# Joining the small blocks of a triangular inverse by 64-row products in opposite quarters of the TensorE array

## The chip, the cores and the metric

The kernel runs on one core of a Trainium2 chip. The metric is the device time of one execution in microseconds (us). The engines are named as in the profile: PE (TensorE's matrix products), PEld (its weight loads), DVE (VectorE), ACT (ScalarE), POOL (GpSimd) and SP (SyncE, which issues the DMAs).

## What is computed

The reference is one block of a network on an input of 8 sequences of 512 tokens with 256 features: half a feed-forward layer, an attention layer with a gated delta rule, and the other half of the feed-forward layer, each added to its input. The change lies in the attention layer, whose core is this recurrence over the tokens, for 16 heads of width 128:

```python
def step(St, inp):
    q_, k_, v_, a_, b_ = inp
    sk = jnp.einsum('bhij,bhj->bhi', St, k_)
    err = sk - v_
    Sn = a_[..., None, None] * St - b_[..., None, None] * err[..., None] * k_[..., None, :]
    o_ = jnp.einsum('bhij,bhj->bhi', Sn, q_)
    return (Sn, o_)
```

q, k and v come from projections (x @ Wq and so on) with a causal convolution of four taps; the output is normalised, gated and projected by Wo.

## The kernel before, in words

The recurrence is not run token by token. A sequence is cut into 4 chunks of 128 tokens, and 4 heads are worked on together (`U = 4`), so there are 4 head groups x 8 sequences x 4 chunks = 128 steps (`STEPS`). In one step the errors of a chunk's 128 tokens are the solution of a unit triangular system of 128 rows for each of the 4 heads. The kernel builds an approximate inverse of that system in float16 and corrects the solution once.

The inverse is built by joining blocks. `first_inverse` (L3074) gives the inverse of blocks of 2 rows. Then six levels, `LEVELS = [2, 4, 8, 16, 32, 64]`, join two neighbouring blocks of `mb` rows into one of `2 * mb`. A level of step `t` is four pieces of work, one after the other:

1. `level_a` (PE, L3098): for each head `u`, the system matrix `am16` (stationary, 128x128) times the 64 columns of the inverse so far (`t16`) that belong to even blocks. The result, 64 columns for each head, goes to the first half of a PSUM bank.
2. `level` on DVE (L1681): multiplies that by a mask of 0 and -1, which keeps the blocks that the level needs, and writes `y16`.
3. `level_b` (PE, L3110 and L3112): for each head two products of 64 columns, which give the new columns of the inverse (`t16`) and of its transpose (`tt16`). The last level (mb = 64) needs L3112 alone.
4. `level` on ACT (L2468; L2462 for the last level): copies both halves of the bank into `t16` and `tt16`.

For the first five levels all the blocks that a level joins lie inside rows 0 to 63 or inside rows 64 to 127: what a 128-row product adds outside these two diagonal quarters is zero or is taken away by the mask. The last level joins the two quarters.

Two steps are in work at a time (`par = t % 2`), each with its own PSUM bank. The order of all work on each engine is written out by hand: `step(s)` (L3278) lists the calls on PE for one step, and mixes levels of steps s, s - 1 and s - 2 with the projections of later steps (`project`, L3274), `gram_k` and `gram_q` (L3036 to L3038), the state update (L3191 to L3193), `state_k` (L3138), the output product (L3245) and others. The first and last steps are written out one by one. The engines wait for each other by semaphores: PE at the head of each call, for the engine that made its operand.

Two other forms of product use a part of the array, both in the first phase: `decay_products` (L865) has a stationary operand of 128 rows and 32 columns and streams 512 columns, and `strengths_turned` (L875) one of 32 rows and 128 columns in float32. They run in 8 groups each, before 240 us.

Of the kernel before, what the change touches and what calls it, by code (L numbers as in the profile page):

```python
# [16 lines left out]
P = 128  # L17
# [12 lines left out]
NL = len(LEVELS)  # L30
# [31 lines left out]
def halves(ap, m, which):  # L62

    return ap.rearrange("p (b two m) -> p b two m", two=2, m=m)[:, :, which, :]
# [913 lines left out]
def attention_phase(ctx, nc, y_out, stream, z16, kit, mem, bank, first, scratch, w):  # L978
# [7 lines left out]
    PJ, LEV, RHS, TURN, OUT, SUM = (0, 1), (2, 3), 4, 5, 6, 7  # L986

    def units(b):
        return bank[b][:, :].rearrange("p (u c) -> p u c", u=U)

    ident, ident16, mask0t, masks, y16, diag = (kit[k] for k in
                                                ("ident", "ident16", "mask0t", "masks", "y16", "diag"))
# [3 lines left out]
    rows, wide, narrow, solve = (mem[k] for k in ("rows", "wide", "narrow", "solve"))  # L996
# [4 lines left out]
    t16, tt16 = (inv[:, 0, 0], inv[:, 1, 0]), (inv[:, 0, 1], inv[:, 1, 1])  # L1001
    am16 = wide[:, 1, 0:U * C].bitcast(F16).rearrange("p (a u c) -> p a u c", a=2, u=U)
# [17 lines left out]
        pe="gram0 gram1 l0 y0 y1 t0 t1 vt kz w0 aw corr ot o upd wo pj0 pj1 pj2 pj3",  # L1020
# [47 lines left out]
    def known(t):  # L1068

        return 0 <= t < STEPS  # L1070
# [1955 lines left out]
    def _(pe):  # L3026
        first_gate, first_up, first_down, decay_products, strengths_turned, first_turned = first_tensor(pe)

        half = U * C // 2

        def at_half(b, o, u):
            return bank[b][:, o + u * C // 2:o + (u + 1) * C // 2]

        def pair_products(dst, a, b, u):

            pe.matmul(dst, a[:, 0, u], b[:, 0, u], start=True, stop=False)  # L3036
            pe.matmul(dst, a[:, 0, u], b[:, 1, u], start=False, stop=False)  # L3037
            return pe.matmul(dst, a[:, 1, u], b[:, 0, u], start=False, stop=True)  # L3038

        def gram_k(t):  # L3040

            if not known(t):
                return
            if t == 0:
                pe.wait_ge(ready["made"], CONSTANTS)
                pe.wait_ge(ready["bases"], NL)
                for b in range(2):
                    pe.wait_ge(ready[f"rows{b}"], KT * (B - b))
                    pe.wait_ge(ready[f"low{b}"], KT * (B - b))
            n, c = divmod(t, NC)  # L3050
            pe.wait_ge(m["pool_kl"], t + 1)
            if known(t - 3):
                need(pe, m["act_oa"], t - 2)
            elif known(t - 1):
                need(pe, m["dve_mix"], t)
            else:
                need(pe, m["dve_at"], t)
            for u in range(U):
                mm = pair_products(units(TURN)[:, u], k16, k16, u)
            mm.then_inc(m["pe_gram0"], 1)  # L3060

        def gram_q(t):

            if not known(t):
                return
            n, c = divmod(t, NC)
            pe.wait_ge(m["pool_kl"], t + 1)
            pe.wait_ge(m["pool_ql"], t + 1)
            need(pe, m["dve_at"], t + 1)
            for u in range(U):  # L3070
                mm = pair_products(units(TURN)[:, u], k16, q16, u)
            mm.then_inc(m["pe_gram1"], 1)
# [15 lines left out]
        def level_a(t, j):  # L3088

            if not known(t):  # L3090
                return
            par, mb = t % 2, LEVELS[j]
            if j == 0:
                pe.wait_ge(m["act_t0"], t + 1)
            else:
                pe.wait_ge(m[f"act_lev{par}"], NL * (t // 2) + j)
            for u in range(U):
                mm = pe.matmul(at_half(LEV[par], 0, u), am16[:, par, u], halves(t16[par][:, u], mb, 0),  # L3098
                               start=True, stop=True)
            mm.then_inc(m[f"pe_y{par}"], 1)  # L3100

        def level_b(t, j):

            if not known(t):
                return
            par, mb = t % 2, LEVELS[j]
            pe.wait_ge(m[f"dve_y{par}"], NL * (t // 2) + j + 1)
            for u in range(U):
                if j < NL - 1:
                    pe.matmul(at_half(LEV[par], 0, u), tt16[par][:, u], halves(y16[:, j, u], mb, 0),  # L3110
                              start=True, stop=True)
                mm = pe.matmul(at_half(LEV[par], half, u), y16[:, j, u], halves(tt16[par][:, u], mb, 1),  # L3112
                               start=True, stop=True)
            mm.then_inc(m[f"pe_t{par}"], 1)

        def v_turned(t):
# [161 lines left out]
        def step(s):  # L3278
            project(s + 1, 2, 2)
            level_b(s - 1, 0)  # L3280
            update(s - 3)
            project(s + 1, 3, 0)
            level_b(s - 2, 4)
            project(s + 1, 3, 1)
            project(s + 1, 3, 2)
            level_a(s - 1, 1)
            level_a(s - 2, 5)
            state_k(s - 2)
            output(s - 4)
            level_b(s - 2, 5)  # L3290
            level_b(s - 1, 1)
            out_turned(s - 3)
            project(s + 2, 0, 0)
            level_a(s - 1, 2)
            first_solution(s - 2)
            project(s + 2, 0, 1)
# [813 lines left out]
```

## Time and profile before

| what | value |
|---|---|
| median of two timed runs | 2321.89 us (2321.43 to 2322.35) |
| span of the profiled execution, first to last instruction | 2320.9 us |
| the timed median less that span | 1.0 us |
| instructions profiled | 66735 |
| PE busy in that span | 2229.9 us, 25520 products |
| DVE, ACT, POOL busy | 1986.9, 2048.7, 2020.6 us |
| mean granted TensorE clock | 0.992 of full speed |

The span and the busy times are of one profiled execution. A product's length in the profile runs from its start to a modelled end, and products are pipelined, so several overlap: the distance from one start to the next tells what a product costs PE, and the length does not. The first phase (feed-forward) fills the span to about 200 us, the 128 steps of attention run from there to about 2190 us, and the last feed-forward layer overlaps their end.

### The profile page before, as it was taken

Reading aid. Unit: us, or ns where it says so; the run is one execution under the profiler, and the core shown is the slowest. Engines: PE = TensorE matmul, PEld = TensorE weight load, DVE = VectorE, ACT = ScalarE, POOL = GpSimd, SP = SyncE. Lnnn points to the kernel's source line nnn. Section 1 sums busy time; section 2 is a strip of 40 time slices with the busy share of each in tenths; the row PEclk is TensorE's granted clock in tenths of the full one; section 3 lists DMA queues with packets and bytes.
Section 4 is the critical chain, followed back from the end, with each engine's and each line's share of the span. In section 5 each row is a group of like instructions: output and inputs, shape, how many; then the busy total and the mean of one; then the engine's idle time right before and its main releaser. Section 6 shows DMA issues by size and latency. Waiting matters only on the chain.

```text
span 2320.9 us, 66735 instructions
## 1 busy us (share of the span) xinstructions
PE 2229.9 (96%) x25520; PEld 1660.0 (72%) x25520; DVE 1986.9 (86%) x4283; ACT 2048.7 (88%) x4148; POOL 2020.6 (87%) x2159
## 2 busy tenths in 40 slices
PE   4999999999999899999998999999999999999999
PEld 2555677777777677777776777777767777777765
DVE  8889888889888788888898988888888888888644
ACT  3886899999999899999998999999989999988765
POOL 4875789999999799999998999999998999989875
PEclk8999999999999999999999999999999999999999
DMA  5342122222222122222222211222322231222001
GB/s 140 120 154 70 45 47 47 47 42 44 43 75 56 47 47 48 48 47 48 52 68 53 46 43 44 48 48 47 81 50 43 47 67 41 46 47 47 13 28 46
DMA packets 174236, 128.93 MB, mean 56 GB/s; under 512 B 122848, under 2 KB 135136, under 8 KB 173792
## 3 DMA queue, kind: packets, MB, share of 16 engines
q1 hardware_dynamic: 173920, 124.66, 23.4%
q8 instruction: 205, 3.36, 0.6%
q14 instruction: 111, 0.91, 0.1%
HBM read 85.69 MB, written 13.77 MB: 43 GB/s over the span
## 4 chain that ended last, share of the span: by engine, by line
PE 74%; DVE 5%; POOL 4%; ACT 3%; issue 1%; DMA 0%; SPq 0%; ACTq 0%; POOLq 0%
PE bank L3274 24%; PE bank L3245 7%; PE bank L3098 4%; PE bank L3138 4%; PE bank L3208 3%; PE bank L3343 3%; PE bank L3209 3%; PE bank L3112 3%; DVE k_rows L1749 3%; PE bank L3110 3%; PE bank L3222 2%; PE bank L3036 2%; PE bank L3038 2%; PE bank L3037 2%; PE bank L3381 2%; PE bank L3128 2%
## 5 line engine op out<-in xcount | busy, mean ns | idle before, releaser
L1749 DVE SCALAR_TENSOR_TENSOR k_rows<-bank,k_prm,k_rows 128x509 f32<-128x509 f32 (+2 forms) x1152 | 841.4, 738 | 9.1 <-ACT k_rows L2359 4.5
L3274 PE MATMUL bank<-k_z,k_kqv 128*128 128x512 f16 x2304 | 645.1, 379 | 18.9 <-DVE k_rows L1749 18.6
L2468 ACT ACTIVATE k_wide<-bank 128x512 f16<-128x512 f32 x640 | 374.2, 596 | 43.2 <-PE bank L3112 39.6
L1681 DVE TENSOR_TENSOR k_y<-bank,k_masks 128x256 f16<-128x256 f32 x768 | 315.5, 414 | 71.2 <-PE bank L3098 70.4
L2359 ACT ACTIVATE k_rows<-bank,k_prm 128x512 f32<-128x512 f32 x384 | 297.9, 776 | 28.1 <-PE bank L3274 26.6
L3098 PEld LDWEIGHTS bank<-k_wide 128*128 128x128 f16 x3072 | 154.7, 97 | 152.7 <-ACT k_wide L2468 72.6
L3112 PE MATMUL bank<-k_wide,k_y 128*128 128x64 f16 x3072 | 257.2, 193 | 0.8 <-DVE k_y L1681 0.8
L3110 PE MATMUL bank<-k_y,k_wide 128*128 128x64 f16 x2560 | 236.4, 193 | 5.2 <-DVE k_y L1681 4.9
L1251 POOL TENSOR_TENSOR k_wide<-k_solve,k_ident 128x512 f16<-128x512 f32 x128 | 163.9, 1281 | 83.9 <-DVE k_solve L1660 81.3
L3274 PEld LDWEIGHTS bank<-k_z,k_kqv 128*128 128x128 f16 x2304 | 176.5, 98 | 79.0 <-DVE k_rows L1749 21.8
L3110 PEld LDWEIGHTS bank<-k_y,k_wide 128*128 128x128 f16 x2560 | 191.9, 98 | 56.6 <-DVE k_y L1681 39.9
L2369 ACT ACTIVATE k_rows<-k_rows 128x512 f32<-128x512 f32 x384 | 229.4, 624 | 0.8 <-DVE k_rows L1749 0.8
L3112 PEld LDWEIGHTS bank<-k_wide,k_y 128*128 128x128 f16 x3072 | 203.5, 98 | 22.0 <-DVE k_y L1681 0.9
L3274 PE MATMUL bank<-k_z,k_gate 128*128 128x512 f16 x768 | 214.6, 379 | 0.0
L3245 PE MATMUL bank<-k_wo,k_solve 128*128 128x256 f16 x1536 | 192.5, 276 | 16.4 <-DMA k_wo<-weight_pairs 16.4
L3098 PE MATMUL bank<-k_wide 128*128 128x64 f16 x3072 | 200.4, 193 | 5.2 <-ACT k_wide L2468 3.3
L2492 ACT ACTIVATE k_narrow<-bank,a_shift,a_rstd 128x128 f32<-128x128 f32 x512 | 192.1, 459 | 2.5 <-POOL a_shift L1330 2.5
L1357 POOL TENSOR_TENSOR k_narrow<-k_narrow,k_rows 128x512 f32<-128x512 f32 x128 | 163.5, 1277 | 34.5 <-ACT k_narrow L2502 33.8
L3209 PE MATMUL bank<-k_solve,k_wide 128*128 128x128 f32 x1024 | 184.9, 277 | 1.8 <-DVE k_solve L1698 1.7
L3245 PEld LDWEIGHTS bank<-k_wo,k_solve 128*128 128x128 f16 x1536 | 149.2, 99 | 34.9 <-DMA k_wo<-weight_pairs 17.0
L1718 DVE BATCH_NORM_STATS2 a_bn<-bank 128x6 f32<-128x128 f32 x512 | 112.9, 282 | 67.3 <-PE bank L3209 67.2
L1651 DVE TENSOR_TENSOR_SCAN a_prod<-a_decay,k_diag 128x516 f32<-128x516 f32 x128 | 158.5, 1238 | 0.5 <-issue 0.2
(176 smaller groups left out, 6857.8 us busy)
## 6 DMA issues: line engine op xcount, KB each, us to landing
a_decay<-decay_rows SPq DMA_DIRECT2D x128, 258.0 KB, 4.3
k_solve<-cumulative_rows SPq DMA_DIRECT2D x96, 258.0 KB, 4.0
weight_pairs<-k_wide SPq DMA_DIRECT2D x15, 512.0 KB, 3.0
k_kqv<-weight_pairs SPq DMA_DIRECT2D x9, 512.0 KB, 4.0
stream<-in_L_attn_x SPq DMA_DIRECT2D x8, 512.0 KB, 7.5
out<-stream SPq DMA_DIRECT2D x7, 512.0 KB, 2.9
k_rows<-in_L_attn_Wk SPq DMA_DIRECT2D x4, 512.0 KB, 4.6
k_rows<-in_L_attn_Wq SPq DMA_DIRECT2D x4, 512.0 KB, 5.1
```

What stands on the lines that cost most here:

```text
L1681: nc.vector.tensor_tensor(even(y16[:, j], mb), bank[LEV[par]][:, 0:U * C // 2].rearrange("p (u b m) -> p u b m", u=U, m=mb), masks[:, j].r ...
L1749: nc.vector.scalar_tensor_tensor(out=dst[:, d:S], in0=bank[PJ[j % 2]][:, 0:S - d], scalar=prm[:, i, U * (n // B) + j, TAPS - 1 - d:TAPS - ...
L2359: nc.scalar.activation((kb, qb, vb)[i][:, n % 2, j], bank[PJ[j % 2]][:, :], ACT.Identity, bias=prm[:, i, h, TAPS:], scale=prm[:, i, h, TAP ...
L2369: nc.scalar.activation(dst, dst, ACT.Silu).then_inc(m[f"act_silu{j}"], 1)
L2468: nc.scalar.activation(both, bank[LEV[par]][:, :].rearrange("p (two b m) -> p two b m", two=2, m=mb), ACT.Copy).then_inc(m[f"act_lev{par}" ...
L2492: ins = nc.scalar.activation(on[:, u], bank[OUT][:, u * D:(u + 1) * D], ACT.Identity, bias=shift[:, u:u + 1], scale=rstd[:, u:u + 1])
L3098: mm = pe.matmul(at_half(LEV[par], 0, u), am16[:, par, u], halves(t16[par][:, u], mb, 0), start=True, stop=True)
L3110: pe.matmul(at_half(LEV[par], 0, u), tt16[par][:, u], halves(y16[:, j, u], mb, 0), start=True, stop=True)
L3112: mm = pe.matmul(at_half(LEV[par], half, u), y16[:, j, u], halves(tt16[par][:, u], mb, 1), start=True, stop=True)
L3209: mm = pe.matmul(units(OUT)[:, u], mix[:, t % 2, u], wv[:, u], start=not c, stop=True)
L3245: mm = pe.matmul(bank[SUM][:, 0:H], o[:, u], wo16[:, wh, u], start=(u == 0 and wh == 0 and o is oh), stop=(u == U - 1 and wh == 1))
L3274: mm = pe.matmul(bank[PJ[j % 2]][:, :], wt, z16[:, zh, k, cols], start=(x == 0), stop=(x == 5))
```

## The change

For the levels that join blocks of 2 to 32 rows (`j < NL - 1`), each product of 128 rows is replaced by two products of 64 rows, one with rows and output partitions 0 to 63, one with 64 to 127. Each has a stationary operand of 64x64 and streams the same 64 columns on its own 64 rows. The last level keeps its products of 128 rows. Waits, semaphores and the work on DVE, ACT, POOL and SP are the same.

```diff
--- before.py
+++ after.py
@@ -3031,6 +3031,10 @@
         def at_half(b, o, u):
             return bank[b][:, o + u * C // 2:o + (u + 1) * C // 2]
 
+        def blocks_of(j):
+
+            return (slice(0, P),) if j == NL - 1 else (slice(0, P // 2), slice(P // 2, P))
+
         def pair_products(dst, a, b, u):
 
             pe.matmul(dst, a[:, 0, u], b[:, 0, u], start=True, stop=False)
@@ -3095,8 +3099,9 @@
             else:
                 pe.wait_ge(m[f"act_lev{par}"], NL * (t // 2) + j)
             for u in range(U):
-                mm = pe.matmul(at_half(LEV[par], 0, u), am16[:, par, u], halves(t16[par][:, u], mb, 0),
-                               start=True, stop=True)
+                for rows in blocks_of(j):
+                    mm = pe.matmul(at_half(LEV[par], 0, u)[rows], am16[rows, par, u, rows],
+                                   halves(t16[par][rows, u], mb, 0), start=True, stop=True)
             mm.then_inc(m[f"pe_y{par}"], 1)
 
         def level_b(t, j):
@@ -3106,11 +3111,12 @@
             par, mb = t % 2, LEVELS[j]
             pe.wait_ge(m[f"dve_y{par}"], NL * (t // 2) + j + 1)
             for u in range(U):
-                if j < NL - 1:
-                    pe.matmul(at_half(LEV[par], 0, u), tt16[par][:, u], halves(y16[:, j, u], mb, 0),
-                              start=True, stop=True)
-                mm = pe.matmul(at_half(LEV[par], half, u), y16[:, j, u], halves(tt16[par][:, u], mb, 1),
-                               start=True, stop=True)
+                for rows in blocks_of(j):
+                    if j < NL - 1:
+                        pe.matmul(at_half(LEV[par], 0, u)[rows], tt16[par][rows, u, rows],
+                                  halves(y16[rows, j, u], mb, 0), start=True, stop=True)
+                    mm = pe.matmul(at_half(LEV[par], half, u)[rows], y16[rows, j, u, rows],
+                                   halves(tt16[par][rows, u], mb, 1), start=True, stop=True)
             mm.then_inc(m[f"pe_t{par}"], 1)
 
         def v_turned(t):
```

In the changed kernel the lines behind L3033 are shifted: `level_a` is L3103 there, `level_b` L3116 and L3118, `project` L3280, `gram_q` L3040 to L3042, `state_k` L3144, the output product L3251. Counted over the whole program, L3103 has 5120 products of 64x64 and 512 of 128 rows, L3116 has 5120 of 64x64, L3118 has 5120 of 64x64 and 512 of 128 rows; before, L3098 and L3112 had 3072 each and L3110 2560. A change between products of 64x64 and others comes 2520 times in PE's order, so there are 1260 stretches of 64x64 products.

PE's order in a step of the middle of the program, from the end of `gram_q` over two calls of `level_a` to the start of a `level_b`, before (the last number of a row is how many stand in a row; the form is that of the output):

```order
L3038 MATMUL bank<-a_q,a_k 128x128
L3098 MATMUL bank<-k_wide 128x64 x4
L3274 MATMUL bank<-k_z,k_kqv 128x512 x2
L3098 MATMUL bank<-k_wide 128x64 x4
L3274 MATMUL bank<-k_z,k_kqv 128x512 x2
L3110 MATMUL bank<-k_y,k_wide 128x64
L3112 MATMUL bank<-k_wide,k_y 128x64
```

The same place in the changed kernel:

```order
L3042 MATMUL bank<-a_q,a_k 128x128
L3103 MATMUL bank<-k_wide 64x64 x8
L3280 MATMUL bank<-k_z,k_kqv 128x512 x2
L3103 MATMUL bank<-k_wide 64x64 x8
L3280 MATMUL bank<-k_z,k_kqv 128x512 x2
L3116 MATMUL bank<-k_y,k_wide 64x64
L3118 MATMUL bank<-k_wide,k_y 64x64
```

Each run of four products of 128 rows has become a run of eight of 64 rows, at the same place between the same neighbours, and in `level_b` the pair L3116, L3118 comes first for rows 0 to 63, then for rows 64 to 127.

PE's order where a middle level and the last level of two steps stand next to each other, then `state_k`, the output product and a `level_b` of the last level ahead of one of a middle level, before:

```order
L3274 MATMUL bank<-k_z,k_kqv 128x512 x4
L3098 MATMUL bank<-k_wide 128x64 x8
L3138 MATMUL bank<-k_narrow 128x128 x4
L3245 MATMUL bank<-k_wo,k_solve 128x256 x12
L3112 MATMUL bank<-k_wide,k_y 128x64 x4
L3110 MATMUL bank<-k_y,k_wide 128x64
L3112 MATMUL bank<-k_wide,k_y 128x64
```

The same place in the changed kernel:

```order
L3280 MATMUL bank<-k_z,k_kqv 128x512 x4
L3103 MATMUL bank<-k_wide 64x64 x8
L3103 MATMUL bank<-k_wide 128x64 x4
L3144 MATMUL bank<-k_narrow 128x128 x4
L3251 MATMUL bank<-k_wo,k_solve 128x256 x12
L3118 MATMUL bank<-k_wide,k_y 128x64 x4
L3116 MATMUL bank<-k_y,k_wide 64x64
L3118 MATMUL bank<-k_wide,k_y 64x64
```

The eight products of `level_a` before were four of a middle level and four of the last level; now the middle level has eight of 64 rows and the last level keeps its four of 128. The order of the calls has not moved.

## Rows read from the trace of the kernel before

**Rows 1.** The page: busy time, share of the span, instructions, by engine

```profile
PE 2229.9 (96%) x25520; PEld 1660.0 (72%) x25520; DVE 1986.9 (86%) x4283; ACT 2048.7 (88%) x4148; POOL 2020.6 (87%) x2159
```

**Rows 2.** The page: the chain that ended last, shares by engine and line

```profile
PE 74%; DVE 5%; POOL 4%; ACT 3%; issue 1%; DMA 0%; SPq 0%; ACTq 0%; POOLq 0%
PE bank L3274 24%; PE bank L3245 7%; PE bank L3098 4%; PE bank L3138 4%; PE bank L3208 3%; PE bank L3343 3%; PE bank L3209 3%; PE bank L3112 3%; DVE k_rows L1749 3%; PE bank L3110 3%; PE bank L3222 2%; PE bank L3036 2%; PE bank L3038 2%; PE bank L3037 2%; PE bank L3381 2%; PE bank L3128 2%
```

**Rows 3.** Busy time in four stretches of attention, with granted clock (PEclk)

```profile
core 0: us, PE busy (x) PEld busy (x) DVE busy (x) ACT busy (x) POOL busy (x), PEclk, DMA share, GB/s
240.00:700.00 460.00, 451.08 (x5586) 346.68 (x5585) 414.31 (x901) 432.10 (x892) 421.20 (x444) 1.00 0.24 49
700.00:1200.00 500.00, 489.79 (x6057) 377.29 (x6054) 444.72 (x977) 468.11 (x966) 461.65 (x484) 0.99 0.23 52
1200.00:1700.00 500.00, 489.96 (x6055) 377.92 (x6052) 443.02 (x969) 468.35 (x965) 461.48 (x482) 0.99 0.23 50
1700.00:2200.00 500.00, 482.66 (x5849) 367.76 (x5846) 424.24 (x952) 453.16 (x939) 449.22 (x483) 0.99 0.22 45
```

**Rows 4.** PE's waits: us in total, times, longest us

```profile
PE bank L3274 <- DVE k_rows L1749: 18.6, 33, 1.8
PE bank L3245 <- DMA k_wo<-weight_pairs: 16.4, 3, 5.7
PE bank L3110 <- DVE k_y L1681: 4.9, 9, 1.0
PE bank L3098 <- ACT k_wide L2468: 3.3, 8, 0.7
```

**Rows 5.** PE's groups by form: count | busy us, mean ns | idle

```profile
L3112 PE MATMUL bank<-k_wide,k_y 128*128 128x64 f16 x3072 | 257.2, 193 | 0.8 <-DVE k_y L1681 0.8
L3110 PE MATMUL bank<-k_y,k_wide 128*128 128x64 f16 x2560 | 236.4, 193 | 5.2 <-DVE k_y L1681 4.9
L3098 PE MATMUL bank<-k_wide 128*128 128x64 f16 x3072 | 200.4, 193 | 5.2 <-ACT k_wide L2468 3.3 <-ACT k_wide L2451 0.9
```

**Rows 6.** Timeline of PE near 1003 us: start us, length us

```profile
1003.28 0.59 PE L3274 MATMUL bank<-k_z,k_kqv 128*128 128x512 f16 x2
1003.71 0.19 PE L3110 MATMUL bank<-k_y,k_wide 128*128 128x64 f16 x1
1003.74 0.19 PE L3112 MATMUL bank<-k_wide,k_y 128*128 128x64 f16 x1
...
1003.95 1.03 PE L3274 MATMUL bank<-k_z,k_kqv 128*128 128x512 f16 x4
```

**Rows 7.** Timeline of PE around the two narrow forms, 229.9 to 239 us

```profile
229.92 0.29 PE L3098 MATMUL bank<-k_wide 128*128 128x64 f16 x4 [0.58 <-ACT k_wide L2468]
230.14 1.47 PE L865 MATMUL bank<-k_z,k_rows 128*32 128x512 f16 x6
231.54 0.61 PE L3274 MATMUL bank<-k_z,k_gate 128*128 128x512 f16 x2
...
237.40 0.59 PE L3274 MATMUL bank<-k_z,k_kqv 128*128 128x512 f16 x2
237.92 1.07 PE L875 MATMUL bank<-k_rows 32*128 32x32 f32 x8
238.93 0.29 PE L3098 MATMUL bank<-k_wide 128*128 128x64 f16 x4
```

**Rows 8.** Timeline of PE's weight loads after a wait, 255 us

```profile
254.97 0.10 PEld L3110 LDWEIGHTS bank<-k_y,k_wide 128*128 128x128 f16 x1 [1.16 <-DVE k_y L1681]
254.98 0.10 PEld L3112 LDWEIGHTS bank<-k_wide,k_y 128*128 128x128 f16 x1
255.01 0.10 PEld L3110 LDWEIGHTS bank<-k_y,k_wide 128*128 128x128 f16 x1
```

**Rows 9.** All engines' waits: who waits for the levels' products

```profile
DVE k_y L1681 <- PE bank L3098: 70.4, 110, 2.9
ACT k_wide L2468 <- PE bank L3112: 39.6, 105, 1.6
```

## The prediction

> **What bounds the kernel now.** I began with the page's busy times: PE stands at 96% of the span, the three others at 86 to 88% [rows 1]. A length on PE runs to a modelled end, so 96% alone proves little; the reader is to see that the chain that ended last says the same, with 74% of it on PE and no other engine over 5%, spread over all of PE's lines [rows 2]. Third, the stretches of attention: from 240 to 2200 us PE is busy for all but 8.9, 10.2, 10.0 and 17.3 us, 46 us together, while DVE, ACT and POOL are each idle for some 5 to 15% of it [rows 3]. The granted clock is 0.99 to 1.00 there, the upper of its two levels, 2.4 GHz. Fourth, what ends PE's idle time: 18.6 us DVE's convolution behind a projection, 16.4 us the load of output weights (three times), and only 4.9 and 3.3 us the levels' partners on DVE and ACT [rows 4]. So PE runs nearly back to back for 90% of the time, and what is added to PE's own stream lengthens the kernel almost one for one. The other engines wait for PE at the levels (DVE 70.4 us, ACT 39.6 us [rows 9]); a longer PE lets them wait more, which costs nothing.
>
> **What a level's product costs PE now.** The mean length of 193 ns [rows 5] is not the cost. Between the start of the first L3110 and the start of the projection behind the eight products lie 1003.95 - 1003.71 = 0.24 us [rows 6], which is 0.029 to 0.030 us a product; two products of 512 columns in front of them take 1003.71 - 1003.28 = 0.43, or 0.216 each. I use 0.029. A level without the last is then 4 x 0.029 in `level_a` and 8 x 0.029 in `level_b`, 0.35 us; there are 5 x 128 = 640 of these.
>
> **The change, term 1: going in and out of the narrow form.** The trace has 8 groups each of two forms that use part of the array, and one place shows both edges [rows 7]. Four products L3098 start at 229.92 and should be through after 4 x 0.029 = 0.116 us, yet the first product of 32 columns starts 0.22 us behind: 0.104 us lost. Its six products should last 6 x 0.216 = 1.296 us, yet the next product of the full array starts 1.40 us behind: 0.104 us lost again. The form with 32 rows does the same on entry: 237.92 - 237.40 = 0.52 us for two products of 0.216, 0.09 us lost. No releaser is named at these places and PE has work queued. So an excursion costs 0.208 us. The change makes 1260 excursions (2520 changes of form in PE's order, 10 a step). If the diagonal quarters behave as these two forms do, that is 1260 x 0.208 = 262 us. No row shows a form of 64x64. From both sides: nothing, if a change between halves and whole needs no break at all, and 262 us; above that only if such a change were dearer than the two measured ones, of which nothing shows a sign. I take 262, as two different forms (narrow in columns, narrow in rows) agree within 0.02 us.
>
> The Trainium skill, TensorEngine Tiling (Array Packing), section Tiling Modes, says that changing the tiling mode, other than changing the tile within one mode, drains the engine. The trace agrees at both forms, with the 0.10 us above as its price. The sum would be the same by it, but it speaks against the first end of the bounds, a change at no cost.
>
> **Term 2: twice as many products.** 7680 products are added (2560 on each of the three lines), and each still streams the same 64 columns, so one product alone is not shorter. They can only be saved by running the two quarters at once. The lower end is full overlap of each pair: no more time than before, 0. A gain below nothing is excluded as far as the rows go: the 32-column form still takes 0.216 us for its 512 columns once it is under way (1.40 us for six, less the edge), so a narrower product does not stream faster. The upper end is no overlap: 12 more products of 0.029 in each of 640 levels, 12 x 0.029 x 640 = 223 us. Between them I go by the distance at which PE can start work when its inputs are there: two weight loads with their products in between start 254.97 and 254.98, 0.01 to 0.02 us apart (0.015), before the array itself sets 0.03 [rows 8]. In `level_a` the order is quarter A, quarter B, A, B, so a pair starts at 0 and 0.015 and the next pair at 0.030: as before. In `level_b` it is A, A, B, B: the second A waits 0.029 for the first, then B starts 0.015 later, its second 0.029 later still, and the next head 0.015 after that: 0.088 us for a head where 0.058 stood, 4 x 0.030 = 0.12 us a level. 640 x 0.12 = 77 us. I take 77, which is nearer to the lower end because two quarters share neither rows nor output partitions.
>
> The Trainium skill, TensorE: Matmul & The Clock Gate, Part 3, reports that products in different tiles of the array start some 4 ns apart and overlap. By that a head of `level_b` would be 0.066 us and the term an estimated 20 us. No row here shows two products overlap in this way.
>
> **Term 3: what the stretching absorbs.** The 46 us in which PE idles between 240 and 2200 us [rows 3] shrink when PE is later and its partners are not. The 16.4 us of the weight load are a wait for a transfer that follows PE's own last use, and stay [rows 4]. The rest, 46 - 16 = 30 us, I take as gone; bounds are 0 and 46.
>
> **The sum**, on the profiled execution: 2320.9 + 262 + 77 - 30 = 2630 us of span; the timed median lies 1.0 us above the span, so 2631 us, 13% slower. Waits and semaphores are the same, the other engines' orders do not move, and behind each changed product stand the same neighbours, so no wait is added. The two products of a quarter write the bank that DVE and ACT read after the last one, as before. A fall of the clock is left out: 0.99 to 1.00 was granted through all that is there now [rows 3].
>
> **Rivals.**
>
> Quarters one after the other, with the edges as above. For it: the trace shows no two products that start nearer than 0.029 us, and two quarters write the same bank. Against it: separate rows, separate output partitions. Time: term 2 at its upper end, 2321.9 + 262 + 223 - 30 = 2777 us. The Trainium skill, TensorEngine Tiling (Array Packing), section Instruction Overhead, bears on it: each product has an overhead of some 60 cycles, so a product of 1 column lasts as long as one of 60, and a factor should not be taken from a dimension that is already small. If that holds across quarters too, 64 columns are too few for an overlap to gain anything, which is this rival's time.
>
> No break at the edges, quarters one after the other. For it: both quarters of a pair together are the whole array in rows and columns, and the two measured forms are not of this shape. Against it: both measured forms pay, in either direction. Time: 2321.9 + 223 - 30 = 2515 us.
>
> The other side, not slower: no break at the edges and full overlap of the pairs. Then nothing is added to PE, and a product over 64 rows may hand its result to DVE and ACT a little earlier, which could end the short waits of 4.9 and 3.3 us [rows 4]: about 2314 us. It turns on the excursion's price: with full overlap and 30 us absorbed, the kernel stays within 2% (46 us) only if an excursion costs less than (46 + 30) / 1260 = 0.06 us, where the measured forms have 0.2.
>
> That the change does not do what it says is not one: PE's order has 15360 products of 64x64 where 7680 of the full array stood.
>
> **How the numbers follow.** I give the forecast 58%, the quarters in a row 27%, free edges with quarters in a row 8%, free edges with overlap 5%, and 2% to other things. The forecast's own range is 2554 (term 2 at 0) to 2661 (nothing absorbed). The range of 2510 to 2790 takes in the second case and the third, and leaves out the fourth and what lies above. What a measurement of this kernel can tell from no change is about 2%. Faster by over 2% needs a saving on PE that nothing here offers: 2%. Within 2% is the fourth case in the main: 5%. Slower by over 2% holds the rest: 93%.
>
> **What would show each step right or wrong.** In the profile after, PE's timeline at a `level_a` between projections: the first 64x64 product 0.10 us later than its neighbour's columns explain, and the next projection 0.10 us late again; if these gaps are missing, term 1 is wrong. In a run of eight L3103, starts in pairs, with the whole run 0.12 us, speak for overlap, 0.23 us for the first rival; a `level_b` should last 0.35 us (0.23 at full overlap, 0.46 in a row). PE's idle rows for DVE and ACT should shrink and the waits of DVE and ACT for PE grow, with the busy times of DVE and ACT as they were. The prediction is wrong altogether if PE is no longer the chain's main part, or if the time stays under 2500 us.

## The result, and the profile after

The changed kernel takes 2582.75 us, median of two runs (2582.62 to 2582.88), against 2321.89: the ratio is 1.112, 95% interval 1.110 to 1.114. It is 261 us slower. The forecast was 2631 us in a range of 2510 to 2790, so direction and range held, and the loss came out 48 us smaller than forecast. The profiled execution spans 2581.2 us at a mean granted clock of 0.994.

The page of the kernel after, its busy times (they answer to [rows 1]) and the chain that ended last ([rows 2]):

```profile
PE 2502.7 (97%) x33200; PEld 1734.5 (67%) x33200; DVE 2099.6 (81%) x4283; ACT 2106.2 (82%) x4148; POOL 2089.9 (81%) x2159
...
PE 72%; DVE 9%; ACT 3%; issue 3%; POOL 1%; DMA 0%; SPq 0%; DVEq 0%; ACTq 0%; POOLq 0%
```

PE has 33200 - 25520 = 7680 products more, as counted, and is still the chain's main part. Its idle rows and the levels' waits on the other engines, kernel after, the whole span (answers to [rows 4, 9]):

```profile
PE bank L3251 <- DMA k_wo<-weight_pairs: 10.9, 3, 3.9
PE bank L3280 <- DVE k_rows L1749: 10.6, 32, 1.8
...
PE bank L3116 <- DVE k_y L1681: 4.3, 9, 1.0
...
PE bank L3103 <- ACT k_wide L2468: 2.7, 7, 0.7
```

```profile
DVE k_y L1681 <- PE bank L3103: 122.8, 175, 3.4
...
ACT k_wide L2468 <- PE bank L3118: 103.2, 203, 1.9
```

The two engines at the levels now wait 226 us for PE instead of 110, and their instructions did not get fewer: they were held up by PE, and not the other way.

Where the time went is read from PE's timeline. An excursion is one stretch of cut products, with a change of form at either end. Kernel after, from the end of `gram_q` over two calls of `level_a` and one of `level_b` to the next projection (answers to [rows 6, 7]; a row with x8 or x2 merges products that start one after the other):

```profile
1001.91 0.22 PE L3042 MATMUL bank<-a_q,a_k 128*128 128x128 f16 x1
1002.06 0.31 PE L3103 MATMUL bank<-k_wide 64*64 64x64 f16 x8
1002.30 0.60 PE L3280 MATMUL bank<-k_z,k_gate 128*128 128x512 f16 x2
1002.84 0.31 PE L3103 MATMUL bank<-k_wide 64*64 64x64 f16 x8
1003.08 0.60 PE L3280 MATMUL bank<-k_z,k_gate 128*128 128x512 f16 x2
1003.62 0.22 PE L3116 MATMUL bank<-k_y,k_wide 64*64 64x64 f16 x2
1003.67 0.20 PE L3118 MATMUL bank<-k_wide,k_y 64*64 64x64 f16 x2
1003.70 0.20 PE L3116 MATMUL bank<-k_y,k_wide 64*64 64x64 f16 x2
1003.73 0.20 PE L3118 MATMUL bank<-k_wide,k_y 64*64 64x64 f16 x2
1003.77 0.20 PE L3116 MATMUL bank<-k_y,k_wide 64*64 64x64 f16 x2
1003.80 0.20 PE L3118 MATMUL bank<-k_wide,k_y 64*64 64x64 f16 x2
1003.83 0.20 PE L3116 MATMUL bank<-k_y,k_wide 64*64 64x64 f16 x2
1003.86 0.20 PE L3118 MATMUL bank<-k_wide,k_y 64*64 64x64 f16 x2
1003.99 0.39 PE L3280 MATMUL bank<-k_z,k_gate 128*128 128x512 f16 x1
```

The reader is to see four things in the starts.

- Two projections that need 2 x 0.216 = 0.43 us are followed by the next 64x64 product after 1002.84 - 1002.30 = 0.54 and 1003.62 - 1003.08 = 0.54 us. So 0.11 us is lost on these ways in, including some 0.01 by which the first projection after a change of form is longer.
- On the way out of `level_b` the projection starts 1003.99 - 1003.86 = 0.13 us behind the last pair, where 0.03 is the distance inside the form: 0.10 us is lost.
- Eight products of `level_a` take 1002.30 - 1002.06 = 0.24 us to the next projection's start, where four whole ones took 0.116; the sixteen of `level_b` take 1003.99 - 1003.62 = 0.37 us, where eight whole ones took 0.232. An excursion therefore costs 0.108 + 0.124 = 0.23 us in `level_a` and 0.108 + 0.138 = 0.25 us in `level_b`.
- Inside a run, the products go in pairs: from 1003.67 to 1003.86 seven pairs start 0.03 us apart, the distance of single products before. Only the second pair comes later, 0.05 behind the first. Both L3116 of a head start before its first L3118, although rows 0 to 63 have both L3116 and L3118 ahead of rows 64 to 127 in the program: the second quarter does not wait for its turn.

These two places stand for the whole trace: the same sum has its median at 0.232 us over the 622 excursions of a `level_a` alone and at 0.246 us over the 623 of a `level_b` alone. So a change of form costs what the two other forms had shown, and the doubled products cost little beyond it. With half of 1260 excursions of each kind, 630 x (0.232 + 0.246) = 301 us was added to PE and 261 arrived.

What a change of form holds up can be seen in PE's weight loads. The load of the first product of a `level_b`, before and after:

```profile
1003.66 0.10 PEld L3110 LDWEIGHTS bank<-k_y,k_wide 128*128 128x128 f16 x1 [0.28 <-DVE k_y L1681]
```

```profile
1003.62 0.11 PEld L3116 LDWEIGHTS bank<-k_y,k_wide 64*64 64x64 f16 x2 [0.42 <-issue]
```

Before, the load starts 0.05 us ahead of its product (1003.71 in [rows 6]), while the projection is still under way. After, it starts together with its product (1003.62), and the profile shows nothing that it waited for. Over the whole trace of the changed kernel a load starts 0.054 us ahead of its product in the median where the form stays, and 0.002 to 0.004 us ahead at the changes of form, in either direction. So the break is time in which PE does not load ahead; what keeps it from loading is not shown.

### The profile page after: what moved, and what is told of

The parts are those of the page before. It is cut to its first block, busy times and chain, and to the rows that moved or that the text cites. A ratio compares the mean times of both kernels' runs of the same rounds, so it can differ in the third digit from the quotient of the medians.

```text
span 2581.2 us, 82095 instructions
## 1 busy us (share of the span) xinstructions
PE 2502.7 (97%) x33200; PEld 1734.5 (67%) x33200; DVE 2099.6 (81%) x4283; ACT 2106.2 (82%) x4148; POOL 2089.9 (81%) x2159
## 4 chain that ended last, share of the span: by engine, by line
PE 72%; DVE 9%; ACT 3%; issue 3%; POOL 1%; DMA 0%; SPq 0%; DVEq 0%; ACTq 0%; POOLq 0%
PE bank L3280 23%; PE bank L3103 6%; PE bank L3116 5%; DVE a_prod L1651 4%; PE bank L3251 4%; PE bank L3214 3%; PE bank L3349 3%; PE bank L3215 3%; PE bank L3118 3%; PE bank L3228 3%; DVE k_rows L1749 3%; PE bank L3040 2%; PE bank L3042 2%; PE bank L3041 2%; PE bank L3387 2%
## 5 line engine op out<-in xcount | busy, mean ns | idle before, releaser
L3280 PE MATMUL bank<-k_z,k_kqv 128*128 128x512 f16 x2304 | 656.0, 382 | 10.8 <-DVE k_rows L1749 10.6
L3103 PEld LDWEIGHTS bank<-k_wide 64*64 64x64 f16 (+1 forms) x5632 | 151.2, 106 | 235.8 <-ACT k_wide L2468 117.5
L3116 PEld LDWEIGHTS bank<-k_y,k_wide 64*64 64x64 f16 x5120 | 191.7, 108 | 156.5 <-issue 105.3
L3118 PE MATMUL bank<-k_wide,k_y 64*64 64x64 f16 (+1 forms) x5632 | 284.3, 193 | 0.8 <-DVE k_y L1681 0.8
L3116 PE MATMUL bank<-k_y,k_wide 64*64 64x64 f16 x5120 | 262.4, 198 | 7.8 <-DVE k_y L1681 4.3
L3103 PE MATMUL bank<-k_wide 64*64 64x64 f16 (+1 forms) x5632 | 228.1, 197 | 7.2 <-ACT k_wide L2468 2.7
L3280 PEld LDWEIGHTS bank<-k_z,k_kqv 128*128 128x128 f16 x2304 | 170.7, 98 | 89.2 <-DVE k_rows L1749 13.7
L3118 PEld LDWEIGHTS bank<-k_wide,k_y 64*64 64x64 f16 (+1 forms) x5632 | 226.5, 108 | 4.9 <-DVE k_y L1681 0.9
L1273 POOL TENSOR_TENSOR k_wide<-k_solve,k_wide 128x512 f16<-128x512 f32 x128 | 225.7, 1763 | 0.0
L1651 DVE TENSOR_TENSOR_SCAN a_prod<-a_decay,k_diag 128x516 f32<-128x516 f32 x128 | 223.6, 1747 | 1.2 <-ACT a_ends L2423 0.7
L3280 PE MATMUL bank<-k_z,k_gate 128*128 128x512 f16 x768 | 219.3, 382 | 0.0
L3251 PE MATMUL bank<-k_wo,k_solve 128*128 128x256 f16 x1536 | 192.0, 276 | 10.9 <-DMA k_wo<-weight_pairs 10.9
L1338 POOL TENSOR_TENSOR a_k<-k_rows,a_k 128x512 f16<-128x512 f32 x128 | 175.5, 1371 | 8.8 <-ACT a_k L2404 8.8
```

Source lines behind the costliest of these rows:

```text
L1651: nc.vector.tensor_tensor_scan(prod[:, :], decay[:, :], diag[:, :, :].rearrange("p u x -> p (u x)"), 0.0, ALU.mult, ALU.add).then_inc(m["d ...
L3103: mm = pe.matmul(at_half(LEV[par], 0, u)[rows], am16[rows, par, u, rows], halves(t16[par][rows, u], mb, 0), start=True, stop=True)
L3116: pe.matmul(at_half(LEV[par], 0, u)[rows], tt16[par][rows, u, rows], halves(y16[rows, j, u], mb, 0), start=True, stop=True)
L3118: mm = pe.matmul(at_half(LEV[par], half, u)[rows], y16[rows, j, u, rows], halves(tt16[par][rows, u], mb, 1), start=True, stop=True)
L3251: mm = pe.matmul(bank[SUM][:, 0:H], o[:, u], wo16[:, wh, u], start=(u == 0 and wh == 0 and o is oh), stop=(u == U - 1 and wh == 1))
L3280: mm = pe.matmul(bank[PJ[j % 2]][:, :], wt, z16[:, zh, k, cols], start=(x == 0), stop=(x == 5))
```

## The experiments

There are two theories. **Edges**: the loss is the break of PE at each change between the 64x64 form and the others, about 0.22 us an excursion, whatever is inside. **Number of products**: the loss is the 7680 more products (issue, weight load, streaming), whatever their place. All ratios are to runs of the kernel before on the same chip.

| kernel | excursions | products more | us | ratio (95% interval) |
|---|---|---|---|---|
| change | 1260 | 7680 | 2582.75 | 1.112 (1.110 to 1.114) |
| one head of four split | 1280 | 1920 | 2577.12 | 1.110 (1.108 to 1.112) |
| whole products, issued twice | 0 | 7680 | 2515.38 | 1.084 (1.082 to 1.085) |
| `level_a` alone split | 636 | 2560 | 2439.85 | 1.051 (1.049 to 1.053) |
| `level_b` alone split | 637 | 5120 | 2445.81 | 1.054 (1.052 to 1.055) |
| first all of one quarter, then the other | as the change | 7680 | 2670.83 | 1.150 (1.149 to 1.152) |
| column halves in place of quarters | 1260 | 7680 | 2582.93 | 1.113 (1.111 to 1.114) |
| change, some calls made adjacent | 1034 | 7680 | 2561.78 | 1.104 (1.102 to 1.105) |
| before, the same calls adjacent | 0 | 0 | 2355.00 | 1.014 (1.013 to 1.016) |
| column halves, projections too | 1135 | 10752 | 2572.23 | 1.108 (1.106 to 1.110) |
| column halves, all float16 products | 399 | 20096 | 2413.82 | 1.039 (1.037 to 1.041) |

**One head of four split** (the same edit in `level_a` and in `level_b`).

```diff
-                for rows in blocks_of(j):
+                for rows in (blocks_of(j) if u == 0 else (slice(0, P),)):
```

> Only the first of the four heads is split into 64-row products, in every level_a and level_b call that the change splits; the other three heads keep 128-row products. 1280 excursions into the 64x64 form remain, with 1920 instead of 7680 products added. Theory of the edges (each excursion costs some 0.22 us, the products next to nothing): 1280 x 0.22 = 280 us on PE, less some 45 us that idle time absorbs, so 2545 to 2575 us. Rival, the number of products (the loss of 261 us is the doubled products): a quarter of it, 2322 + 65 = 2387 us.

Measured 2577.12 us, 256 us above before: a quarter of the added products brings 98% of the loss. The number of products as the cause is out; 2577 is 2 us above the upper end that the edges gave. One `level_b` of this kernel on PE's timeline:

```profile
999.90 0.60 PE L3280 MATMUL bank<-k_z,k_gate 128*128 128x512 f16 x2
1000.43 0.22 PE L3116 MATMUL bank<-k_y,k_wide 64*64 64x64 f16 x2
1000.48 0.20 PE L3118 MATMUL bank<-k_wide,k_y 64*64 64x64 f16 x2
1000.61 0.20 PE L3116 MATMUL bank<-k_y,k_wide 128*128 128x64 f16 x1
1000.65 0.19 PE L3118 MATMUL bank<-k_wide,k_y 128*128 128x64 f16 x1
```

The second row starts 0.53 us behind two projections worth 0.43, and the first whole product comes 0.13 us behind the last 64x64 pair, where 0.03 is the distance inside the form. Both breaks are there with one head in the form.

**Whole products issued twice** (in both calls).

```diff
-                for rows in blocks_of(j):
+                for rows in ((slice(0, P),) * (1 if j == NL - 1 else 2)):
```

> No split: every product of the five lower levels is issued twice in its 128-row form (the second overwrites the first with the same values). 7680 products are added as in the change, no excursion. A pure lengthening of PE by 7680 x 0.029 = 223 us with no edge. Theory of the edges: what idle time absorbs is some 45 us whatever the cause, so 2490 to 2530 us. If nothing is absorbed 2545 us. Rival, the number of products as such (a fixed cost for each issue, whatever its form): about the time of the change, 2583 us.

Measured 2515.38 us, 194.5 above before, in the range of the edges' theory. PE was given 223 us, so some 28 us were absorbed, near the 30 of the prediction's third term. It also sets the price of a doubling without overlap: 7680 whole products cost 194 us, while one head's 1920 halved ones with the edges cost 256.

**One of the two calls alone.** In the first, `level_b` runs over whole products (`for rows in (slice(0, P),)` in place of `blocks_of(j)`), in the second `level_a` does.

> The change in level_a alone; level_b keeps 128-row products. 636 excursions, 2560 products added. Theory of the edges: 636 x 0.23 = 146 us on PE, less 20 to 45 us absorbed: 2420 to 2450 us. Rival, the number of products: a third of 261 us, 2409 us.

> The change in level_b alone; level_a keeps 128-row products. 637 excursions, 5120 products added. Theory of the edges: 637 x 0.245 = 156 us on PE, less 20 to 45 us absorbed: 2430 to 2460 us, within 15 us of the kernel with level_a alone. Rival, the number of products: two thirds of 261 us, 2496 us.

Measured 2439.85 and 2445.81 us: 119 and 125 us above before. They lie 6 us apart, in the ranges of the edges; the number of products had asked for 2409 and 2496. Together they make 244 of the change's 261 us. By 636 x 0.232 = 148 and 637 x 0.246 = 157 us added to PE, 29 and 32 us are absorbed in either.

**First one quarter, then the other** (in both calls). This asks the step of the prediction that went by program order.

```diff
-            for u in range(U):
-                for rows in blocks_of(j):
+            for rows in blocks_of(j):
+                for u in range(U):
```

> As the change, with the loops exchanged: all products of rows 0 to 63 first (4 in level_a, 8 in level_b), then all of rows 64 to 127. If products start in program order whatever their quarter, the two quarters hardly overlap: 0.12 us more in each level_a and 0.23 us in each level_b, 640 x 0.35 = 220 us, so about 2780 to 2800 us. If each quarter works through its own products and the second is let past the first, as the trace of the change seems to show, the time stays at 2583 us within 15 us.

Measured 2670.83 us, 88 above the change: neither answer. The timeline of one `level_b` and one `level_a` of this kernel tells why (rows between them left out):

```profile
1001.53 0.21 PE L3116 MATMUL bank<-k_y,k_wide 64*64 64x64 f16 x1
1001.58 0.19 PE L3118 MATMUL bank<-k_wide,k_y 64*64 64x64 f16 x1
1001.62 0.19 PE L3116 MATMUL bank<-k_y,k_wide 64*64 64x64 f16 x1
1001.65 0.19 PE L3118 MATMUL bank<-k_wide,k_y 64*64 64x64 f16 x1
1001.68 0.22 PE L3116 MATMUL bank<-k_y,k_wide 64*64 64x64 f16 x2
...
1001.93 0.19 PE L3118 MATMUL bank<-k_wide,k_y 64*64 64x64 f16 x1
1002.05 0.66 PE L3228 MATMUL bank<-k_ident,k_narrow 128*128 128x128 f32 x4
...
1003.07 0.32 PE L3103 MATMUL bank<-k_wide 64*64 64x64 f16 x8
1003.32 0.40 PE L3166 MATMUL bank<-k_solve,k_wide 128*128 128x128 f16 x4
```

In `level_b` four products run alone, then come pairs (x2), and the last four run alone: the run takes 1002.05 - 1001.53 = 0.52 us where the change takes 0.37. In `level_a`, with four products a quarter, the run takes 0.25 us against 0.24: all are paired. The first product of a quarter can be told by its length, 0.21 us against 0.19. The second quarter's first starts beside the fifth of the first quarter in `level_b`, and beside the first in `level_a`; over the trace this is so in 620 of 623 and in 621 of 622 runs. In both calls it is thus ahead of three older products of the first quarter, and of no more. 640 x (0.15 + 0.01) = 102 us on PE stand against 88 measured.

**Column halves in place of quarters**: all 128 rows stay in both operands, only the output is cut.

```diff
-                    mm = pe.matmul(at_half(LEV[par], 0, u)[rows], am16[rows, par, u, rows],
-                                   halves(t16[par][rows, u], mb, 0), start=True, stop=True)
+                    mm = pe.matmul(at_half(LEV[par], 0, u)[rows], am16[:, par, u, rows],
+                                   halves(t16[par][:, u], mb, 0), start=True, stop=True)
```

(and the two products of `level_b` in the same way)

> As the change, but each product keeps all 128 rows of both operands and only its output is cut to 64 partitions (a stationary operand of 128 rows and 64 columns). The same 1260 excursions, the same 7680 products added. Theory of the edges: at least the price of the edges, so not under 2570 us. If products that share their rows overlap when their outputs lie apart: 2583 us within 20 us. If they need rows of their own: up to 12 x 0.029 x 640 = 223 us more, 2780 to 2810 us.

Measured 2582.93 us, the change's time within 0.2 us. Products that share all their rows overlap as well as those in opposite quarters, as long as their outputs lie on other partitions. The edges' price is no property of the 64x64 form.

**Fewer edges by order.** Two pairs of level calls of a step are moved next to each other, with quarters and with whole products.

```diff
-            level_b(s - 1, 0)
             update(s - 3)
             project(s + 1, 3, 0)
+            level_b(s - 1, 0)
             level_b(s - 2, 4)
```

(and `project(s + 2, 2, 1)` ahead of `level_a(s, 0)`, so that `level_a(s - 1, 4)` follows it)

> The change, with two pairs of level calls of a step moved next to each other in PE's order (level_b(s - 1, 0) to level_b(s - 2, 4), level_a(s, 0) to level_a(s - 1, 4)). 1034 excursions instead of 1260, as many products. Theory of the edges: 226 x 0.22 = 50 us less on PE than the change; against the same order with 128-row products (the kernel beside it) the loss falls from 261 to some 210 us. Rival, the number of products: that difference stays at 261 us.

> The kernel before with the same two moves in PE's order and 128-row products: the measure for the kernel beside it. Both theories: within 2% of the kernel before, 2310 to 2365 us, as only waits for DVE and ACT could change.

Measured 2561.78 and 2355.00 us: the loss between the two is 207 us in place of 261. 226 excursions fewer took 54 us away, 0.24 us each; the edges had said 50. The order by itself costs 33 us, so this gives no better kernel.

**No edges although everything is narrow.** If the break is paid for the change of form, giving the neighbours the same form must take it away. First the projections are cut into two column halves too, then all float16 products of the attention phase.

```diff
-                mm = pe.matmul(bank[PJ[j % 2]][:, :], wt, z16[:, zh, k, cols], start=(x == 0), stop=(x == 5))
+                for part_of_out in (slice(0, P // 2), slice(P // 2, P)):
+                    mm = pe.matmul(bank[PJ[j % 2]][part_of_out, :], wt[:, part_of_out], z16[:, zh, k, cols],
+                                   start=(x == 0), stop=(x == 5))
```

> As the kernel with column halves (128 rows, 64 output partitions), and the projections (512 columns each) cut into two column halves too. 1135 excursions instead of 1260, 4608 products of 512 columns more (3072 pairs in place of 3072 whole products). Theory of the edges, with halves that overlap: 125 x 0.22 = 28 us less than 2583, plus at most 3072 x 0.007 = 22 us for starting the second half, so 2550 to 2585 us. Rival, the number of products: more products cost more, above 2600 us; if halves of 512 columns do not overlap, some 3072 x 0.216 = 660 us more.

> All float16 products of the attention phase in column halves (levels with the last one, projections, Gram products, solutions, updates, output), only the float32 ones and the transposes stay whole. 399 excursions instead of 1260, more than 19000 products above the kernel before. Theory of the edges: 399 x 0.22 = 88 us for the edges, 20 us for the levels' pairs, up to 12000 x 0.003 = 36 us for the others', less 30 us absorbed: 2400 to 2440 us, so faster than the change although it has twice as many products throughout. Rival, the number of products or the narrow form as such: slower than the change, above 2600 us.

Measured 2572.23 us, then 2413.82. The first says that halves of 512 columns overlap too: 3072 products more, and the time falls. (3072 is the number; the 4608 in the expectation is wrong.) The second has three times fewer excursions and 12416 products more than the change, and is 169 us faster than it; 399 x 0.22 = 88 us of edges stand against 92 us measured above the kernel before (the expectation's other terms, 20 and up to 36 us for pairs less 30 absorbed, nearly cancel). PE's timeline of that kernel, a `level_b` start and a `level_a` between narrow neighbours:

```profile
999.94 0.20 PE L3118 MATMUL bank<-k_y,k_wide 128*64 128x64 f16 x2
...
1000.16 0.20 PE L3120 MATMUL bank<-k_wide,k_y 128*64 128x64 f16 x2
1000.19 0.60 PE L3287 MATMUL bank<-k_z,k_gate 128*64 128x512 f16 x4
...
1000.85 0.60 PE L3287 MATMUL bank<-k_z,k_gate 128*64 128x512 f16 x4
1001.28 0.29 PE L3105 MATMUL bank<-k_wide 128*64 128x64 f16 x8
1001.41 0.38 PE L3287 MATMUL bank<-k_z,k_gate 128*64 128x512 f16 x2
```

The projection follows the last pair of `level_b` after 0.03 us, two pairs of 512 columns take 1001.28 - 1000.85 = 0.43 as two whole products did, and the eight products of `level_a` take 0.13 us to the next projection: no break on either side. None of the kernels beats the kernel before.

## Why the prediction was right, and where not

**The bound.** PE was the bound and stayed it: what lengthened PE lengthened the kernel, 87% of the 223 us that twice the whole products brought, and 87% (261 of 301) of what the change brought.

**Term 1, the edges: right.** The forecast took 0.208 us an excursion from two other narrow forms and 1260 excursions, 262 us. That a form of 64x64 would cost the same was an assumption, and it held: 0.11 us is lost on a way in, 0.10 on a way out. The excursions measure 0.23 and 0.25 us with all that is in them, and the adjacent calls gave 0.24 for one taken away. The first bound, no break between halves and whole, is out, and with it the two rivals with free edges. The Trainium skill, TensorEngine Tiling (Array Packing), section Tiling Modes, has the rule that a change of mode drains the engine; the runs agree, also in its other half, as quarters of one form start in pairs every 0.03 us without a break.

**Term 2, the doubled products: the step that failed.** The prediction put 0.12 us on each `level_b`, as "the second A waits 0.029 for the first, then B starts 0.015 later". PE does not start the products of two quarters in program order: the trace shows the second quarter's first product ahead of the first quarter's second, and the kernel with the loops exchanged shows it ahead of three older products. What is left is the first pair's longer start and the pairs' slightly longer distance: beyond the 0.208 of the edges the excursions show 0.024 in `level_a` and 0.038 in `level_b`, so 640 x 0.062 = 40 us where the forecast had 77. The sign given for it shows the same: from its first start to one distance behind its last pair a `level_b` lasts 1003.86 - 1003.62 + 0.03 = 0.27 us, near the 0.23 of full overlap and not the 0.35 forecast. The rival with the quarters in a row (2777 us) is out by the same rows: pairs start 0.03 us apart. The rule that speaks against small dimensions (the Trainium skill, TensorEngine Tiling (Array Packing), section Instruction Overhead) does not decide here: products of 64 columns start in pairs every 0.032 us, where single whole ones take 0.029. The figure of some 4 ns between products in different tiles (the Trainium skill, TensorE: Matmul & The Clock Gate, Part 3) agrees with the change's trace, where the second of a pair starts 0.006 us behind the first in the median. Its strict order of starts does not fit the run in which the loops are exchanged, and there the measurement decides.

**Term 3, the absorption: near in size, but not by the way forecast.** 30 us were forecast, as PE's idle time of 46 us less the 16.4 of the wait for the output weights, which was to stay. 28 us were absorbed with whole products twice, 29 and 32 with one call split, 40 with the change (301 - 261). Yet PE's idle time in the profile fell by only 12.5 us with the change (2320.9 - 2229.9 = 91.0 us before, 2581.2 - 2502.7 = 78.5 after) and by 9.7 with whole products twice (2513.8 - 2432.5 = 81.3), and the wait for the output weights did not stay: it fell to 10.9 us. Most of what was absorbed was waiting that PE's modelled lengths cover. The starts show it: beyond the median distance of each form, and beyond 0.232 and 0.246 us for each excursion, PE's starts stood 151 us further apart in sum before and 110 after, which is 41 us less. That 30 came near is in part luck.

**The sum** is then 262 + 40 - 40 = 262 us against 261 measured. It closes because the last term was taken as the rest; what the starts add is that PE's waiting fell as a whole, so nothing besides the excursions is needed to explain the loss. The forecast's 309 was too large by term 2 (37 us) and a little by term 3 (10 us). Both errors point the same way, so none hid another. The range was wide enough to hold the times of two rivals (2515 and 2777 us) as well, so that it held says little about the mechanism; the experiments do.

**A sign that missed.** The busy times of DVE and ACT were to stay as they were. They rose from 1986.9 to 2099.6 and from 2048.7 to 2106.2 us. PE's waiting as a whole fell all the same, from 151 to 110 us, so this is not where the 261 us came from.

## What to carry to other kernels

Before cutting products into parts of the array, count how often PE will change between the cut form and the whole one, and price each excursion at a fifth of a microsecond: here 1260 of them, with the products inside, cost 261 us, more than the 194 of issuing every whole product of the five levels twice. Halves and quarters overlap well, but a product that streams the same columns gains nothing by it when both halves were already worked on at once. If a cut form is wanted, keep all neighbours in it, alternate the parts product by product, and look at the starts in the timeline, as lengths hide all of this. Idle time in the profile does not tell how much a longer PE can absorb, either: here the modelled lengths covered most of it.

## What the runs showed of the hardware that was not expected

Products whose outputs lie on different halves of the partitions overlap, whether they share rows (column halves) or not (quarters): pairs of 64 columns start every 0.03 us, and two pairs of 512 columns take 0.43 us as two whole products do. PE lets a product of one quarter start ahead of three older ones of the other. At a change of form it loads no weights ahead, 0.002 to 0.004 us before the product in place of 0.054.

A slower PE also moved DVE and POOL against each other. DVE's scan (L1651) took 1223 ns in the median before and 1980 after, POOL's L1273 1157 and 2078. In the changed kernel they lie side by side, as in these rows of DVE, then of POOL:

```profile
1072.69 1.98 DVE L1651 TENSOR_TENSOR_SCAN a_prod<-a_decay,k_diag 128x516 f32<-128x516 f32 x1
```

```profile
1072.42 1.16 POOL L1338 TENSOR_TENSOR a_k<-k_rows,a_k 128x512 f16<-128x512 f32 x1
1073.54 2.09 POOL L1273 TENSOR_TENSOR k_wide<-k_solve,k_wide 128x512 f16<-128x512 f32 x1
```

The ends tell more than the lengths. The scan ends 1.09 us behind the end of L1338 (1074.67 against 1073.58), and L1273 ends 0.96 us behind the end of the scan (1075.63). In the changed kernel 85 of the 128 scans start while L1338 runs, and in the median they end 1.09 us behind it; before, one did. The trace looks as if these three took turns, with the waiting counted in their lengths; no run here took them apart. The scan's busy time grew by 65 us in this way (158.5 to 223.6) and L1273's by 76 (149.2 to 225.7). DVE's share of the chain went from 5% to 9%, but PE was 97% busy, and its waiting fell.
